# Segment sums from transposed edge attributes, and a node table zeroed in 28 transfers

**Profile.** The page is one execution under the profiler, slowest core; times in us unless marked ns, Lnnn a source line. Parts: engine busy times, 40 slices in busy tenths (PEclk is TensorE's granted clock), DMA queues, the critical chain, the costliest instruction groups (busy, mean ns, idle before and its releaser), DMA issues. The chain is left out here.

```text
span 1316.5 us, 26379 instructions
## 1 busy us (share of the span) xinstructions
PE 1081.6 (82%) x5888; PEld 788.1 (60%) x5888; DVE 1081.2 (82%) x3658; ACT 917.1 (70%) x2055; POOL 818.0 (62%) x792
## 2 busy tenths in 40 slices
PE   1787899999999999999999188877777777777762
PEld 0555688888888888888888145544444444444442
DVE  3888488998989898898989379999888878887882
ACT  0555478898988889898889455676646665666582
POOL 0677777777777741221212664777777777777776
PEclk9888899999999999999999598999989998999885
DMA  7999567767777776665655321112111212222111
GB/s 264 342 328 330 179 180 219 223 213 230 221 230 230 229 216 184 196 190 186 197 184 176 110 51 43 36 45 46 50 52 51 56 53 55 55 56 56 49 41 36
DMA packets 145073, 193.89 MB, mean 147 GB/s; under 512 B 36459, under 2 KB 70744, under 8 KB 145018
## 3 DMA queue, kind: packets, MB, share of 16 engines
q1 hardware_dynamic: 105998, 123.63, 30.7%
q0 software_dynamic: 25088, 43.70, 12.0%
q10 hardware_dynamic: 13932, 26.02, 5.6%
HBM read 97.82 MB, written 102.96 MB: 153 GB/s over the span
## 5 line engine op out<-in xcount | busy, mean ns | idle before, releaser
L417 POOL DMA_INDIRECT rows<-table_scratch,gather_i x196 | 197.2, 1006 | 250.2 <-SPq L386 192.6
L417 POOL DMA_INDIRECT attr_sb<-table_scratch,src_idx x196 | 209.3, 1068 | 78.7 <-issue 74.7
L410 POOL DMA_INDIRECT out<-an,out_idx x196 | 216.3, 1104 | 64.7 <-issue 61.3
L410 POOL DMA_INDIRECT table_scratch<-rows,scatter_i x196 | 194.4, 992 | 97.1 <-issue 50.6
L1024 PE MATMUL bank<-w_sb,hT 128*128 128x128 f32 x1568 | 201.1, 281 | 0.0
L1024 PEld LDWEIGHTS bank<-w_sb,hT 128*128 128x128 f32 x1568 | 182.4, 191 | 22.2 <-issue 22.2
L550 ACT ACTIVATE o<-o,nb,rs 128x128 f32<-128x128 f32 x392 | 160.8, 487 | 0.0
L601 ACT ACTIVATE xT<-bank 128x512 f32<-128x512 f32 x49 | 29.3, 597 | 164.5 <-PE bank L1046 164.5
L565 ACT ACTIVATE hT<-bank,b_sb 128x512 f32<-128x512 f32 x196 | 122.4, 676 | 5.4 <-PE bank L1013 5.4
L557 ACT ACTIVATE x<-x,nb,rs 128x128 f32<-128x128 f32 x294 | 123.0, 486 | 2.6 <-DVE nb L779 2.6
L534 ACT ACTIVATE x_hi<-bank 128x512 fp32r<-128x512 f32 x98 | 58.6, 598 | 69.0 <-PE bank L999 69.0
(11 more groups left out here) (157 smaller groups left out, 2868.2 us busy)
## 6 DMA issues: line engine op xcount, KB each, us to landing
table_scratch<-zeros ACTq DMA_DIRECT2D x49, 512.0 KB, 6.8
an<-table_scratch SPq DMA_DIRECT2D x98, 256.0 KB
xn<-x SPq DMA_DIRECT2D x98, 256.0 KB
table_scratch<-x SPq DMA_DIRECT2D x98, 256.0 KB
out<-o SPq DMA_DIRECT2D x98, 256.0 KB
attr_sb<-attr SPq DMA_DIRECT2D x48, 256.0 KB
reset_sb<-reset_scratch SPq DMA_DIRECT2D x49, 128.0 KB, 3.0
table_scratch<-rows,scatter_i POOLq DMA_INDIRECT x196
```

Of the source, the lines that this page charges most:

```text
L410: pool.indirect_dma_start(out=target, out_offset=bass.IndirectOffsetOnAxis(ap=index[:, j:j + 1], axis=0), in_=source(j), in_offset=None, b ...
L417: pool.indirect_dma_start(out=target(j), out_offset=None, in_=source, in_offset=bass.IndirectOffsetOnAxis(ap=index[:, j:j + 1], axis=0), b ...
```

**Old kernel.**

| what | value |
|---|---|
| time, median of 3 runs | 1319.7 us (1319.22 to 1322.48) |
| span of the profiled execution | 1316.5 us |
| PE busy | 1081.6 us (82%) |
| DVE busy | 1081.2 us (82%) |
| ACT busy | 917.1 us (70%) |
| POOL busy | 818.0 us (62%) |
| zero transfers | 49 of 512 KB |
| attribute loads | 48 of 256 KB, and the last tile in two parts |

**Computes.**

```python
# layer 0: mean of the edge attributes of each destination, then an MLP
sums   = segment_sum(edge_attr, dst, num_segments=num_nodes)
counts = segment_sum(ones, dst, num_segments=num_nodes)
agg    = sums / maximum(counts, 1.0)[:, None]
x = layernorm(x + relu(concat([x, agg]) @ W1 + b1) @ W2 + b2)
# layer 1: attention over the edges, 8 heads, softmax per destination
x = layernorm(x + attention(x, edges) @ out_w.T + out_b)
```

**Patch.** The host pads the attributes to 49 tiles and lays each tile out as 128 features by 512 edges, so a load has 2 KB rows. The scan reads that tile from SBUF and the mask from PSUM; the forward transposes, the mask copy on ScalarE and the separate load of the last tile are gone. VectorE scales one column of 128 edges and ScalarE three. The table is zeroed from a 7 KB row per partition (28 transfers, the first shorter), four of them ahead of the loop instead of thirteen and two per four tiles in it instead of three. The first node load now waits for all zeros, since the zeros lie in a buffer that the node stage uses.

```diff
-ZROWS = -(-NODES // (EG * P))
+ZROWS = 14
 ZSTEP = P * ZROWS
-ZFILLS = 3
-ZFIRST = EG - 1 - EG // 4 * ZFILLS
+ZN = -(-NODES // ZSTEP)
+ZLAP = ZN * ZSTEP - NODES
+ZFIRST = ZN - (EG - 1) // 2
+MEAN_DVE = 1
...
+        zeros = o2[:, :, :, :].rearrange("p a b c -> p (a b c)")
+        attrT = attr_sb[:, :, :, :].rearrange("p k j e -> p k (j e)")
...
             def attr_load(g, k):
-                wait(sp, s["a_T"], g - 3)
+                wait(sp, s["a_scan"], g - 3)
                 stand(sp, "gate_sp")
-                sp.dma_start(attr_sb[:, k, :, :],
-                             attr[bass.ds(g * GROUP, GROUP), :].rearrange("(j p) f -> p j f", p=P))\
-                    .then_inc(attr_in[k], 16)
+                sp.dma_start(attrT[:, k, :], attr[bass.ds(g * P, P), :]).then_inc(attr_in[k], 16)
...
-                sp.wait_ge(s["zeroed"], node_zeros(g, k))
-                if isinstance(g, int) and g == 3:
-                    sp.wait_ge(s["a_scan"], EG)
-                stand(sp, "gate_sp")
                 sp.dma_start(an[:, k, :, :], node_rows(table_d, g)).then_inc(node_in[k], 16)
+            sp.wait_ge(s["zeroed"], ZN)
             mean_load(0, 0)
...
             def zero_fill(z, done):
-                base = min(z * ZSTEP, NODES - ZSTEP) if isinstance(z, int) else z * ZSTEP
-                act.dma_start(table_d[bass.ds(base, ZSTEP), :].rearrange("(p a b) f -> p a (b f)", p=P, b=4),
-                              zeros[:, :].unsqueeze(1).to_broadcast((P, ZROWS // 4, 4 * P))).then_inc(done, 16)
-
-            for z in range(3):
-                zero_fill(z, s["zero_first"])
-            act.wait_ge(s["rcount_in"], 16)
-            for z in (*range(3, ZFIRST), EG - 1):
-                zero_fill(z, s["zero_first"])
+                act.dma_start(table_d[bass.ds(z * ZSTEP - ZLAP, ZSTEP), :].rearrange("(p a) f -> p (a f)", p=P),
+                              zeros[:, 0:ZROWS * P]).then_inc(done, 16)
+
+            act.dma_start(table_d[0:ZSTEP - ZLAP, :].rearrange("(p a) f -> p (a f)", a=4 * TILES),
+                          zeros[0:(ZSTEP - ZLAP) // (4 * TILES), :]).then_inc(s["zero_first"], 16)
+            for z in range(1, ZFIRST):
+                zero_fill(z, s["zero_first"])
...
-                if 1 <= k <= ZFILLS and (not isinstance(g, int) or g < EG):
+                if k % 2 == 1 and inside(g, EG - 1):
+                    done = zero_out[k // 2]
                     if not isinstance(g, int) or g >= 4:
-                        act.wait_ge(zero_out[k - 1], slot_count(g, k, 16, 1))
+                        act.wait_ge(done, slot_count(g, k, 16, 1))
                         act.sem_inc(s["zeroed"], 1)
-                    zero_fill(q * ZFILLS + k - 1 + ZFIRST, zero_out[k - 1])
-                if inside(g, EG):
-                    act.wait_ge(s["a_T"], g + 1)
-                    wait(act, s["a_scan"], g - 1)
-                    nc.scalar.activation(same_sb[:, k % 2, :], banks[4 + k % 2][:, :], ACT.Copy)\
-                        .then_inc(s["a_same"], 1)
+                    zero_fill(ZFIRST + 2 * q + k // 2, done)
...
-                    for j in range(TILES // 2, TILES):
+                    for j in range(MEAN_DVE, TILES):
...
             def sums(g, k, _=None):
                 if inside(g, EG):
-                    dve.wait_ge(s["a_same"], g + 1)
+                    dve.wait_ge(s["a_mask"], g + 1)
+                    dve.wait_ge(attr_in[k], slot_count(g, k, 16))
...
-                    V.tensor_tensor_scan(sumT[:, k, :], same_sb[:, k % 2, :], banks[k % 2][:, :], start,
+                    V.tensor_tensor_scan(sumT[:, k, :], banks[4 + k % 2][:, :], attrT[:, k, :], start,
                                          ALU.mult, ALU.add).then_inc(s["a_scan"], 1)
...
+            dve.wait_ge(s["zeroed"], ZN)
             dve.wait_ge(s["weights_in"], 16 * 8)
...
-                    for j in range(TILES):
-                        src = attr_tail[:, j, :] if last else attr_sb[:, k, j, :]
-                        T.transpose(banks[k % 2][:, j * P:(j + 1) * P], src, ident[:, :])
```

More of the change, by code:

```diff
@@ L88, in build @@
         eps = sb("eps", [P, 1])
-        zeros = sb("zeros", [P, 4 * P])
         src_i = sb("src_i", [P, ET], I32)
@@ L114, in build @@
         rows = sb("rows", [P, EG, TILES, P])
-        attr_tail = sb("attr_tail", [P, TILES, P])
         reset_sb = sb("reset_sb", [P, 4, GROUP], BF16)
@@ L151, in build @@
         first_i, first_f, first_c = lend(x1, 7, EG, I32, NG), lend(x1, 8, EG, parts=NG), lend(x1, 9, EG, parts=NG)
[L152 to L155, removed]
+        edge_end_i, edge_end = lend(xn, 0, 1, I32), lend(xn, 1, 1)
+        last_i, last_f = lend(xn, 2, 1, I32, EG), lend(xn, 3, 1, parts=EG)
+        base_i, base_f, base_c = lend(xn, 4, NG, I32, EG), lend(xn, 5, NG, parts=EG), lend(xn, 6, NG, parts=EG)
+        zbase_i, zbase_f, zbase_c = lend(xn, 7, ZN, I32, EG), lend(xn, 8, ZN, parts=EG), lend(xn, 9, ZN, parts=EG)
+        zeros = o2[:, :, :, :].rearrange("p a b c -> p (a b c)")
         same_bf = sb("same_bf", [P, EROW], BF16)
         reset_bf = sb("reset_bf", [P, EROW], BF16)
-        rcount_l = xn[0:ET // 2, 0, 0:2, :]
-        same_sb = an[:, 3, :, :].rearrange("p j f -> p (j f)").bitcast(BF16).rearrange("p (a e) -> p a e", e=GROUP)
+        rcount_l = aT[0:ET // 2, 0, 0:2 * P].rearrange("t (b p) -> t b p", b=2)
+        attrT = attr_sb[:, :, :, :].rearrange("p k j e -> p k (j e)")
         src_idx = sb("src_idx", [P, 4, TILES], I32)
@@ L184, in build @@
         banks = [ctx.enter_context(nc.psum_tensor(f"bank{i}", [P, GROUP], F32)) for i in range(8)]
-        names = """weights_in ident_in bias_row_in zero_first rows_in tiles_in attr_tail_in zeroed bias_out bias_in masks_out rcount_out rcount_in
+        names = """weights_in ident_in bias_row_in zero_first rows_in tiles_in zeroed bias_out bias_in masks_out rcount_out rcount_in
             consts_set zeros_set iota_done gate_sp gate_dve setup_v setup_t setup_c gate
-            a_T a_same a_scan a_back a_mean a_mean_act
+            a_mask a_scan a_back a_mean a_mean_act
             w1_split n_T n_x_hi n_evac n_lo n_h n_relu n_y n_z n_stats n_aggr n_sd n_rs n_nb n_x1 n_x1_act n_z2 n_stats2 n_aggr2 n_sd2 n_rs2 n_nb2 n_out needs_made
@@ L193, in build @@
         attr_in = [sem(f"attr_in{k}") for k in range(4)]
-        zero_out = [sem(f"zero_out{k}") for k in range(ZFILLS)]
+        zero_out = [sem(f"zero_out{k}") for k in range(2)]
         dst_in = [sem(f"dst_in{k}") for k in range(4)]
@@ L240, in node_rows @@
             return t[bass.ds(node_base(g), GROUP), :].rearrange("(p j) f -> p j f", j=TILES)
[L242 to L246, removed]
         def stand(eng, gate):
@@ L282, in mask_load @@
             def mask_load(g, k):
-                wait(sp, s["a_T"], g - 3)
+                wait(sp, s["a_mask"], g - 3)
                 stand(sp, "gate_sp")
@@ L292, in _ @@
                 .then_inc(s["rcount_in"], 16)
[L294 to L301, removed]
             sp.wait_ge(s["setup_c"], 5)
@@ L315, in edge_load @@
             def edge_load(g, k, _=None):
-                if not isinstance(g, int) or 4 <= g < EG - 1:
+                if not isinstance(g, int) or 4 <= g < EG:
                     attr_load(g, k)
@@ L405, in _ @@
             nc.gpsimd.iota(base_i, pattern=[[GROUP, NG]], base=0, channel_multiplier=0).then_inc(s["iota_done"], 1)
-            nc.gpsimd.iota(zbase_i, pattern=[[ZSTEP, EG]], base=0, channel_multiplier=0).then_inc(s["iota_done"], 1)
+            nc.gpsimd.iota(zbase_i, pattern=[[ZSTEP, ZN]], base=-ZLAP, channel_multiplier=0).then_inc(s["iota_done"], 1)
             def scatter(target, index, source, done):
@@ L431, in _ @@
                     pool.wait_ge(s["a_mean_act"], g + 1)
-                    pool.wait_ge(s["zeroed"], pool.value_load(need_zeroed[:, g:g + 1], min_val=1, max_val=EG))
+                    pool.wait_ge(s["zeroed"], pool.value_load(need_zeroed[:, g:g + 1], min_val=1, max_val=ZN))
                     stand(pool, "gate")
@@ L501, in mean_act @@
             def mean_act(g, k, q):
-                if isinstance(g, int) and g == 3:
-                    act.wait_ge(s["zero_first"], 16 * (ZFIRST + 1))
+                if isinstance(g, int) and g == 2:
+                    act.wait_ge(s["zero_first"], 16 * ZFIRST)
                     act.sem_inc(s["zeroed"], ZFIRST)
-                if 1 <= k <= ZFILLS and (not isinstance(g, int) or g < EG):
+                if k % 2 == 1 and inside(g, EG - 1):
+                    done = zero_out[k // 2]
                     if not isinstance(g, int) or g >= 4:
-                        act.wait_ge(zero_out[k - 1], slot_count(g, k, 16, 1))
+                        act.wait_ge(done, slot_count(g, k, 16, 1))
                         act.sem_inc(s["zeroed"], 1)
-                    zero_fill(q * ZFILLS + k - 1 + ZFIRST, zero_out[k - 1])
-                if inside(g, EG):
-                    act.wait_ge(s["a_T"], g + 1)
```

(32 more changed lines are left out.)

**Forecast.** DMA engines bound the start: after 20 us, 37.5 MB take 103 us near 365 GB/s, zeros end near 124 us, node loads add 4 us. The node stage starts at 128 to 129 instead of 140.16 us: 1308 us, range 1299 to 1316.

**After the run.** New time over old: 1.0087, so slower.

The changed kernel takes 1333.43 us (median of 6 runs, 1328.74 to 1335.21); the kernel before, measured beside it, takes 1322.33 us (6 runs, 1319.22 to 1326.75). The ratio is 1.0087, with a 95% interval of 1.0065 to 1.0108: slower by 11 us, where 1308 us was forecast.

A forecast was written before the change was run, and what follows sets the result against it.

The forecast's parts named there:

- the node stage decides the end: From about 140 us the node stage keeps TensorE busy without a gap; the change pays only by starting it sooner.
- about 6 MB would be moved by 20 us: Ahead of the node loads: about 6 MB of some 43.5 MB done by 20 us, 37.5 MB remaining.
- the DMA engines would be the limit: Before the node stage: DMA engines already full at 343 GB/s, same bytes moved, an earlier start mostly becomes waiting for zeros.
- 128 to 129 us: Start of the node stage: its first transpose expected then, instead of at 140.16 us.
- the first scan at 21 to 23 us: Start of the tile loop: with ScalarE out of the way, the first scan comes then instead of at 33.25 us.
- freeing the scan of ScalarE's mask copy: First tile: the scan no longer waits for ScalarE's 12.72 us of issuing zero transfers and the mask copy after them.
- the full DMA rate near 365 GB/s: Transfers before the node stage: attributes in 2 KB instead of 512-byte rows raise 343 to near 365 GB/s, 103 us instead of 109.
- 4 us from the last zeros to the first node transpose: Between zeroing and node stage: zeros done near 124 us, then node loads take 4 us more.
- the strongest way to slower: End of the tile loop: last two large transfers trail it near 310 GB/s, node stage starts at 147 us, giving 1327 us.

**Why the prediction was wrong.**

The main cause of the measured outcome is one transfer, not the design of the change. The 28 zero transfers do not divide the table evenly, so the first is shorter and was written as 101 partitions of 8 KB. 101 is a prime number, and the trace shows the transfer's 101 packets of 8 KB one after another from 9.10 to 44.15 us, at 24 GB/s, where the core moves 374 GB/s with all 16 engines at work. What stood behind them, ScalarE's wait for the early transfers and two small loads, kept the first stage waiting, VectorE for 18.76 us before the fifth tile. With the same bytes written as 96 rows of 8 KB and 80 rows of 512 bytes, the 96 packets were done at 12.79 us and the kernel took 1306.82 us instead of 1333.43 us; the kernel before took 1320.09 us and 1322.33 us beside them. With such a transfer of 101 rows put alone into the kernel before, that kernel took 1343.62 us instead of 1320.09 us; there ScalarE's queue was held for 34.65 us, and the first scan with it.

The Trainium skill states this (DMA: Bandwidth & Descriptors, the section "Why a DMA increments its semaphore by 16 and not by 1"): a transfer runs on the largest number of engines, up to 16, that divides the slowest dimension of both sides, so 96 partitions run on 16 engines, 100 on 10 and 127 on one. By that rule 101 run on one, 94 on two, and 112 on 16. The runs agree: with the first transfer as 101 rows, as 94 rows and a small rest, and as 112 rows and a small rest, the kernel took 1333.43, 1315.24 and 1305.53 us, and the packets of the 101 rows ran singly, those of the 94 rows in pairs. The trace does not number the engines; it shows how many are busy.

Point by point:

- The forecast said that the node stage decides the end and that only its start moves. That held: from the node stage's first transpose to the end it was 1178.1 us with the change and 1176.3 us before.
- It said that about 6 MB would be moved by 20 us and that the DMA engines would be the limit from then on, all of them. This is the step that failed. The rate up to 20 us was 149 GB/s, which is 3.0 MB, and from 36 to 56 us it was 118 GB/s. The transfers were counted in bytes against the rate of 16 engines; the shape of each was not looked at. At the forecast's 365 GB/s the first transfer's bytes are 2.3 us; they took 35 us. With 96 rows in place of 101 the rate up to 20 us was 276 GB/s, 5.5 MB, and from 36 to 56 us 367 GB/s; the node stage then started at 126.81 us, where 128 to 129 us was forecast.
- It put the first scan at 21 to 23 us. It came at 30.84 us, because the load of the reciprocal counts released TensorE only at 29.68 us; that its packets had to take turns with the 8 KB ones on the busy engine is the reading that fits, though the trace does not number the engines. With 96 rows the scan came at 21.94 us, so freeing the scan of ScalarE's mask copy is worth about what was said.
- It put the full DMA rate near 365 GB/s once the attributes come in 2 KB rows. Measured from 60 to 120 us: 374 GB/s, against 333 GB/s before. It put the gain down to the attributes alone. In these 60 us the zeros gained too: per time of the engines their queue moved 401 GB/s instead of 339, and the queue with the attributes 340 instead of 297. It expected 4 us from the last zeros to the first node transpose; it was 4.9 us, counted from the split of W1 at 147.77 us, which waits for the zeros (the first transpose came at 152.67 us).
- It named as the strongest way to slower that the last large transfers trail the tile loop. They hardly did: once the tile loop was over, VectorE waited 0.46 us for the last zeros. The loss came from the first transfer.

Where the lost time stood: against 96 rows, the node stage started 25.9 us later with 101 rows (152.67 against 126.81 us). The first tile's scan came 8.9 us later, and the wait before the fifth tile's scan is 18.1 us longer than with 96 rows (18.76 against 0.71); together 27 us, of which the loop caught up about one. Against the kernel before, the rest of the change gained some 13 us (1306.82 against 1320.09), and the 101 rows cost twice as much.

What stays open is how much of the second delay hung on each of its two causes. ScalarE waited for the four early transfers until 51.83 us, and the 1 KB mask row of the fifth tile moved at 54.44 us, so the mask row came last, by some 3 us. Both waits go away with the transfer's shape, and neither was removed by itself.

**What to carry to other kernels.**

When a transfer is redrawn, look at the number of rows on its outermost dimension and not only at its bytes and row length: the odd piece left over by an uneven division is where a bad number comes from, and it can be split into two good ones, as 101 rows of 8 KB into 96 and a rest of 80 rows of 512 bytes. Here a stretch in which every engine waited for transfers while the DMA share was 0.35 was the mark of work piled on one engine; the share of a queue, times 16, told on how many (0.96 for 101 rows, 1.95 for 94). Small loads on which a stage's start hangs can pay for such a transfer even if nobody needs it soon.

**What the runs showed of the hardware that was not expected.**

- Two rows decide: with 94 rows of 8 KB in the first transfer the kernel took 1315.24 us, with 96 rows 1306.82 us. The 94 packets were done at 25.15 us, the 96 at 12.79 us.
- A transfer on one engine can also hold the queue that issued it. In the kernel before with a transfer of 101 rows put in, the issue of the next transfer took 34.65 us; the median issue of a 512 KB zero transfer in the kernel before took 0.55 us. In the changed kernel the longest issue of a full zero transfer took 12.86 us, the median one 0.34 us. Why the queue stops was not tested.
- On the busy engine the two queues took turns by packets, not by bytes. In the changed kernel, from 36 to 52 us, nearly always one packet of SyncE's queue, of 8 bytes to 1.5 KB, moved between two zero packets of 7 or 8 KB. So a 1 KB load issued at 35.45 us moved only at 54.44 us, behind the weight loads issued before it, while the DMA engines together were busy for only 0.35 of the time.
